# A convolution block on eight cores: image 2 stacked in two halves, and the mixing of images 2 to 14 gathered into one row of wide matmuls

## What was changed

Image 2 gets its stack as images 0 and 1 do, in two row halves that SyncE issues; GpSimd no longer issues DMAs for it. Loads of image 5 and half of image 6 go ahead of those halves, in place of later steps. The statistics and the normalisation of image 3 and of the next ones follow new lists: the chain for image 3 starts at step 5 (it was step 3), and its five chunks are normalised in steps 8 to 10 (they were in 6 to 8). The means of image 2 are taken at the last pass of chunk 1 and no longer in its middle. Each of images 2 to 14 is mixed in one go, 15 matmuls over the whole 128 columns after its fifth chunk and two more; its five additions follow in the same step of VectorE. `y_sb` has nine buffers and no longer six.

```diff
@@ -70,7 +70,7 @@
 XR = 10
 NR, ER = 2, 3
 YR, OR = 4, 3
-YS = 6
+YS = 9
 Y_SCALE = 16.0
 
 MIX_LAG = 3
@@ -80,13 +80,16 @@
 STORE_LAG = [15, 15, 15, 15, 15, 15, 15, 15, 15, 12, 10, 10, 7, 5, 4]
 
 
-NORMALISED = [10, 10, 10, 12, 13, 15, 15, 17, 19, 20, 22, 24, 25, 25]
+NORMALISED = [10, 10, 10, 12, 13, 15, 15, 15, 15, 17, 18, 20, 21, 23, 25]
 NORM_AHEAD = 11
-MEASURED = [15, 15, 15, 18, 20, 22, 24, 25, 26, 27, 28, 29]
-STATS_AHEAD = 18
-LOAD_AHEAD = 22
+MEASURED = [15, 15, 16, 17, 18, 19, 20, 21, 23, 25, 26, 28, 30]
+STATS_AHEAD = 19
+LOAD_AHEAD = 23
 FIRST = 3
-LOADED = 5
+LOADED = [(m, h) for m in range(1, 6) for h in range(2)] + [(6, 0)]
+
+
+IN_HALVES = 3
 
 
 
@@ -189,7 +192,7 @@
         lo_made = sem("lo_made")
         first_lo_made = sem("first_lo_made")
         stack_loaded = [sem(f"stack_loaded{s}") for s in range(ER)]
-        first_stacked = [[sem(f"first_stacked{m}_{h}") for h in range(2)] for m in range(2)]
+        first_stacked = [[sem(f"first_stacked{m}_{h}") for h in range(2)] for m in range(IN_HALVES)]
         rest_loaded = [sem(f"rest_loaded{s}") for s in range(ER)]
         y_made = sem("y_made")
         y_hi_made = sem("y_hi_made")
@@ -225,11 +228,11 @@
 
         def wait_stacked(eng, m):
 
-            if m < 2:
+            if m < IN_HALVES:
                 for h in range(2):
                     eng.wait_ge(first_stacked[m][h], 16 * COPIES)
             else:
-                n = m // ER + (1 if m % ER == 2 else 0)
+                n = m // ER
                 eng.wait_ge(stack_loaded[m % ER], 16 * COPIES * n)
                 eng.wait_ge(rest_loaded[m % ER], 16 * 2 * COPIES * n)
 
@@ -253,8 +256,14 @@
 
             return bass.AP(tensor=ap.tensor, offset=ap.offset, ap=list(ap.ap) + [[0, n]])
 
+
         def mixed_by(t):
-            return min(T, max(0, t + 1 - MIX_LAG))
+            n = min(T, max(0, t + 1 - MIX_LAG))
+            return n // NCH * NCH if 2 * NCH <= n < T - NCH else n
+
+
+        def added_by(t):
+            return mixed_by(t) if mixed_by(t) - mixed_by(t - 1) == NCH else mixed_by(t - 1)
 
         def stack_copy(eng, m, copy, part, done):
 
@@ -305,7 +314,7 @@
                 a, b = span(first, last)
                 b = min(b, SPAN)
                 sp.dma_start(stacked[copy:P - SLOTS + copy + 1:SLOTS, m, :, BASE + a:BASE + b],
-                             split[:, m, copy // 2, a:b]).then_inc(first_stacked[m][h], 16)
+                             split[:, m % NR, copy // 2, a:b]).then_inc(first_stacked[m][h], 16)
 
             for k, (first, last) in enumerate(PIECES):
                 a, b = ROW0[first] * HW, (ROW0[last] + ROWS[last]) * HW
@@ -326,8 +335,13 @@
             for h in range(2):
                 for copy in range(COPIES):
                     stack_first(1, copy, h)
+            for m, h in LOADED[-3:]:
+                load(m, h)
+            for h in range(2):
+                for copy in range(COPIES):
+                    stack_first(2, copy, h)
             for t in range(T + STORE_LAG[-1] + STORE_GAP):
-                for m in range(2, B):
+                for m in range(IN_HALVES, B):
                     if t == normalised_step(m) + 1:
                         for copy in range(COPIES):
                             stack_copy(sp, m, copy, 0, stack_loaded[m % ER])
@@ -336,9 +350,9 @@
                         if t == NCH * m + 2 + STORE_LAG[m] + STORE_GAP * h:
                             begun(t)
                             store(m, h)
-                for m in range(LOADED, B):
+                for m in range(1, B):
                     for h in range(2):
-                        if t == max(0, NCH * m - LOAD_AHEAD) + 2 * h:
+                        if (m, h) not in LOADED and t == max(0, NCH * m - LOAD_AHEAD) + 2 * h:
                             begun(t)
                             load(m, h)
 
@@ -411,7 +425,6 @@
                     first_normalise(t)
                 for t in range(NCH * m, NCH * (m + 1)):
                     low_part(t)
-            stack_rest(2)
             for t in range(3 * NCH, T):
                 low_part(t)
                 if t % NCH == NCH - 1:
@@ -689,7 +702,7 @@
 
             for t in range(T):
                 chain(t, 0)
-                for i in range(mixed_by(t - 2), mixed_by(t - 1)):
+                for i in range(added_by(t - 1), added_by(t)):
                     add_residual(i)
                 chain(t, 1)
                 for i in range(measured(t), measured(t + 1)):
@@ -698,7 +711,7 @@
                 if t > 0:
                     y_lo(t)
                 chain(t, 3)
-            for t in range(mixed_by(T - 2), T):
+            for t in range(added_by(T - 1), T):
                 add_residual(t)
 
         @block.tensor
@@ -706,15 +719,14 @@
             def conv(t):
 
                 m, c = divmod(t, NCH)
-                if m < 2:
+                if m < IN_HALVES:
                     if c in (0, 2):
                         pe.wait_ge(first_stacked[m][c // 2], 16 * COPIES)
                 else:
                     wait_stacked(pe, m)
                 wait(pe, y_lo_made, t + 1 - YR)
                 for k in range(PASSES):
-                    if k == PASSES // 2:
-                        statistics(t)
+                    statistics(t, k)
                     for j in range(TILES):
                         if j == TILES - 1:
                             off = (k // 3 - 1) * PITCH + k % 3 - 1
@@ -728,6 +740,16 @@
                             start=(k == 0), stop=(k == PASSES - 1))
                 mm.then_inc(y_made, 1)
 
+            def mix_image(m):
+                for t in range(NCH * m, NCH * (m + 1)):
+                    n = ROWS[t % NCH] * HW
+                    wait(pe, added, t + 1 - OR)
+                    pe.wait_ge(y_lo_made, t + 1)
+                    for k, (w, y) in enumerate(((0, 0), (0, 1), (1, 0))):
+                        mm = nc.tensor.matmul(out_ps[:, t % OR, 0:n], mix_w16[:, w, :], y_sb[:, t % YS, y, 0:n],
+                                              start=(k == 0), stop=(k == 2))
+                    mm.then_inc(mixed, 1)
+
             def mix(t):
                 n = ROWS[t % NCH] * HW
                 wait(pe, added, t + 1 - OR)
@@ -765,12 +787,12 @@
                     nc.tensor.matmul(out_ps[0:96, 0, 0:TILES * 120], stacked[:, ER - 1, 0, 0:96],
                                      stacked[:, ER - 1, :, 0:120], start=True, stop=True)
 
-            def statistics(t):
+            def statistics(t, k):
 
                 for m in range(2, B):
-                    if t == (1 if m == 2 else CHAIN_STEP[m] + 1):
+                    if (t, k) == ((1, PASSES - 1) if m == 2 else (CHAIN_STEP[m] + 1, PASSES // 2)):
                         means(m)
-                    if t == (2 if m == 2 else CHAIN_STEP[m] + 2):
+                    if (t, k) == (2 if m == 2 else CHAIN_STEP[m] + 2, PASSES // 2):
                         variances(m)
 
             pe.wait_ge(tables_loaded, 16)
@@ -785,8 +807,11 @@
 
                 if t == MIX_LAG:
                     pe.wait_ge(mix_made, 1)
-                for i in range(mixed_by(t - 1), mixed_by(t)):
-                    mix(i)
+                if mixed_by(t) - mixed_by(t - 1) == NCH:
+                    mix_image(mixed_by(t - 1) // NCH)
+                else:
+                    for i in range(mixed_by(t - 1), mixed_by(t)):
+                        mix(i)
             for t in range(mixed_by(T - 1), T):
                 mix(t)
```

## The program it belongs to

```python
# x: (128, 128, 48, 48) float32
def _gn(v, G=32, eps=1e-5):            # group norm: 4 channels x 48 x 48 pixels a group
    ...
    return ((g - m) / jnp.sqrt(s + eps)).reshape(v.shape)
# conv: depthwise taps, then a mix of channels
yc = _dwconv(xc, cen_tensor)                      # 32 channels, 3x3
yh = _dwconv(xh, dir_tensor[:, None, :])          # 24 channels, a row of 5
yv = _dwconv(xv, dir_tensor[:, :, None])          # 24 channels, a column of 5
yd1 = _dwconv(xd1, dir_tensor[:, :, None] * eye)  # 24 channels, a diagonal of 5
yd2 = _dwconv(xd2, dir_tensor[:, :, None] * eye[:, ::-1])
out_cen = mix(cen2cen, yc) + mix(par2cen, yh + yv) + mix(dia2cen, yd1 + yd2)
od_cen = mix(cen2dir, yc)
out_dirs = [od_cen + mix(dir2dir, t) for t in (yh, yv, yd1, yd2)]
...
x = x + conv(_gn(x), ...)
```

## Where the time went without the edit

| what | value |
|---|---|
| times of three runs | 234.96, 238.14, 241.34 us; median 238.14 us |
| the profiled execution | 238.36 us; span of its slowest core (core 1) 236.6 us |
| spans of the eight cores | 230.1 to 236.6 us |
| busy share of TensorE matmul, VectorE, ScalarE, GpSimd | 87%, 72%, 68%, 59% |
| chain that ended last | TensorE 72%, VectorE 9%, ScalarE 7%, issue 4%, DMA 3% |
| waits of TensorE for `y_ps` put down to issue | 4.6 us in 6 waits, longest 1.73 us |
| first convolution matmul | 23.34 us |
| DMA | 68.03 MB, mean 288 GB/s |

### Its profile

One profiled execution on the slowest core, in us unless ns is written; L12 is line 12 of the kernel. 1 busy time (PEld: TensorE's weight loads), 2 busy tenths in 40 slices (PEclk: granted clock), 3 DMA queues, 4 the chain that ended last, 5 costly groups with the idle time before them and its releaser, 6 DMA issues.

```text
span 236.6 us, 9727 instructions; the slowest of 8 cores (230.1 to 236.6 us)
## 1 busy us (share of the span) xinstructions
PE 206.8 (87%) x4130; PEld 166.0 (70%) x4130; DVE 171.5 (72%) x406; ACT 160.6 (68%) x253; POOL 140.3 (59%) x178
## 2 busy tenths in 40 slices
PE   0097779998899999979979999999999999999990
PEld 0054455896587687757748999979998868998660
DVE  4489788867888777885857878788888755545461
ACT  8152795699577777876767878788888878532320
POOL 9457877769933747565484767675767676620000
PEclk9999997999999999999999999999999999999998
DMA  7899984869778799999989799999996989397424
GB/s 140 269 313 313 294 325 128 269 247 294 272 240 280 281 302 329 337 328 374 266 269 369 270 347 359 346 358 288 386 348 261 372 324 372 118 364 268 202 111 167
DMA packets 21931, 68.03 MB, mean 288 GB/s; under 512 B 6016, under 2 KB 7936, under 8 KB 21888
## 3 DMA queue, kind: packets, MB, share of 16 engines
q1 hardware_dynamic: 15168, 54.50, 66.9%
q0 software_dynamic: 6720, 12.91, 16.3%
HBM read 19.05 MB, written 18.87 MB: 160 GB/s over the span
## 4 chain that ended last, share of the span: by engine, by line
PE 72%; DVE 9%; ACT 7%; issue 4%; DMA 3%; POOL 2%; SPq 1%; DVEq 0%; ACTq 0%; POOLq 0%
PE y_ps L725 53%; PE out_ps L738 17%; ACT split L438 3%; DMA images<-x 3%; DVE piece_stats L520 3%; ACT xn_piece L432 2%; ACT y_sb L454 1%; POOL stacked L269 1%; DVE split L604 1%; DVE y_sb L612 1%; DVE images L619 1%; POOL split L381 1%; SPq L312 1%; PE stat_ps L757 1%; PE stat_ps L749 0%
## 5 line engine op out<-in xcount | busy, mean ns | idle before, releaser
L725 PE MATMUL y_ps<-stacked,conv_w 128*32 128x480 f16 (+1 forms) x2880 | 173.8, 363 | 4.6 <-issue 4.6
L725 PEld LDWEIGHTS y_ps<-stacked,conv_w 128*32 128x32 f16 x2880 | 121.2, 97 | 28.9 <-issue 8.9
L381 POOL TENSOR_TENSOR split<-xn_piece,split 128x480 f16<-128x480 f32 (+1 forms) x75 | 76.8, 1033 | 56.4 <-ACT split L438 54.3
L454 ACT ACTIVATE y_sb<-y_ps,y_scale 128x480 f16<-128x480 f32 (+1 forms) x80 | 51.5, 643 | 53.3 <-PE y_ps L725 53.3
L612 DVE SCALAR_TENSOR_TENSOR y_sb<-y_ps,y_scale,y_sb 128x480 f16<-128x480 f32 (+1 forms) x80 | 55.5, 693 | 43.3 <-ACT y_sb L454 42.7
L738 PE MATMUL out_ps<-y_sb,mix_w 128*32 128x480 f16 (+1 forms) x960 | 74.0, 361 | 0.3 <-issue 0.2
L438 ACT ACTIVATE split<-images,norm_bias,norm_scale 128x480 f16<-128x480 f32 (+1 forms) x80 | 60.1, 761 | 2.7 <-DVE norm_bias L563 2.7
L432 ACT ACTIVATE xn_piece<-images,norm_bias,norm_scale 128x480 f32<-128x480 f32 (+1 forms) x71 | 53.9, 760 | 0.3 <-POOL split L381 0.3
L520 DVE BATCH_NORM_STATS2 piece_stats<-images 128x6 f32<-128x480 f32 (+1 forms) x80 | 49.3, 629 | 5.3 <-DMA images<-x 5.3
L738 PEld LDWEIGHTS out_ps<-y_sb,mix_w 128*32 128x32 f16 x960 | 44.3, 97 | 9.0 <-issue 1.2
L619 DVE SCALAR_TENSOR_TENSOR images<-out_ps,images 128x480 f32<-128x480 f32 (+1 forms) x80 | 49.9, 627 | 0.0
(11 more groups left out here) (40 smaller groups left out, 50.3 us busy)
## 6 DMA issues: line engine op xcount, KB each, us to landing
stacked<-split SPq DMA_DIRECT2D x42, 299.8 KB, 4.2
stacked<-split POOLq DMA_DIRECT2D x84, 149.9 KB, 4.8
images<-x SPq DMA_DIRECT2D x15, 720.0 KB, 7.7
out<-images SPq DMA_DIRECT2D x15, 720.0 KB, 7.4
images<-x SPq DMA_DIRECT2D x16, 432.0 KB, 7.8
out<-images SPq DMA_DIRECT2D x15, 432.0 KB, 7.5
stacked<-split SPq DMA_DIRECT2D x6, 375.0 KB, 4.4
stacked<-split SPq DMA_DIRECT2D x6, 224.5 KB, 3.9
```

The costliest lines, as they stand in the source:

```text
L381: nc.gpsimd.tensor_tensor(rows(split[:, m % NR, 1, :], at, ROWS[c]), xn(t).rearrange("p (r w) -> p r w", w=HW), rows(split[:, m % NR, 0, : ...
L454: nc.scalar.activation(y_sb[:, t % YS, 0, 0:n], y_ps[:, t % YR, 0:n], ACT.Identity, scale=y_scale[:, 0:1]).then_inc(y_hi_made, 1)
L725: mm = nc.tensor.matmul(y_ps[WIDE * j:WIDE * (j + 1), t % YR, 0:ROWS[c] * HW], conv_w16[:, j, k, :], rows(stacked[:, m % ER, j, :], BASE + ...
```

## A guess before measuring

TensorE was taken to bound the middle, busy for all of 144 to 156 us. Some 6 us gained early, less about 1 us at chunk 15, left about 5 us: 232.5 us, range 227.5 to 237.5 us.

## Measured

New time over old: 1.0442, so slower.

The kernel became slower: 247.89 us (median of four runs, 245.48 to 249.2) against 237.48 us before, a ratio of 1.0442 with a 95% interval of 1.0292 to 1.0592. The profiled execution took 249.2 us; its slowest core, core 2, spans 247.4 us, and the eight cores span 239.5 to 247.4 us. It is the longest of the four runs: in the others the mean span of the cores is 1.3 to 2.7 us shorter, so up to 2.7 us of what its trace shows may be its own.

What follows compares the result with a forecast made beforehand.

Steps and rivals of the forecast that it cites:

- The early chunks gain about 6 us: Before 70 us: shorter statistics waits (0.9 and 2.00 us), no clock drop (1.7), GpSimd time back (1.5); some 6 us.
- The 1.5 us for GpSimd's DMAs: From 48 to 60 us: part of GpSimd's 6 x 0.546 us on image 2's DMAs comes back, about 1.5 us.
- A wait of up to 4 us comes at chunk 15: Image 3, normalised two steps later, makes TensorE wait up to 4 us; partly covered by the early lead, costing about 1 us.
- the case for a slower time: 26 tile switches at 0.2 us, 4 us at chunk 15 with lowered clock: 242 us; slower by over 2%: chance 0.08.
- The row of mixes adds nothing: Middle: five mixes take about 3 us, additions of 0.63 us keep up with 0.60 us a mix; nothing added.
- TensorE is full in the middle: TensorE, busy for all of 144 to 156 us, carries the remaining gain of about 5 us to the end.

Runs made afterwards that it cites:

- narrow rows: Rows of mixes on four column tiles of 32, not the whole array, against the changed kernel with image 3 as before, 12 ahead, image 7 loaded early; ratio 1.0131.

## Review

### Why the prediction was wrong

The main cause of the slower time is late stacks. The row of five mixes stands just before the step in which each image's last chunk is normalised, so that the copies of its stack start 7.94 us after the row's start, where they start 3.21 us after it with one step more. After chunk 20 TensorE waits for 2.8 us at the first matmuls of the images (0.1 us before) and for 1.4 us more for statistics, as the next loads are issued late too. Normalising 12 chunks ahead and not 11, and nothing else, brought the changed kernel from 247.89 to 239.91 us (ratio to before 1.0442 and 1.0138), and the time from chunk 20 to 79 from 153.4 to 147.0 us (145.0 before). The other part is image 3, which the new lists normalise two steps later: with the change's mixing undone the kernel was still at 1.0279 of before, and with image 3 normalised as before, 12 chunks ahead and image 7 loaded in time, the mixing over the whole array kept, it was at 0.9998.

One run limits this account. With image 3 as before, still 11 ahead and image 7's load as in the change, the copies of later stacks started as late as in the change, but its profiled execution took 146.8 us from chunk 20 to 79. Its other three executions were longer, by 1.1 to 4.9 us in the mean of the cores. So copies that start this late cost much in one profiled execution and little in another. What makes the difference, DMA traffic or what the start of the kernel leaves behind, is not shown; that one step more takes the waits away is.

- *The early chunks gain about 6 us.* Mostly right: chunk 10 came 4.4 us sooner (50.4 us for 54.8). The waits for statistics fell from 1.28 and 2.00 us to 0.46 and 0.35 us and the clock stayed at 1.00 from 36 to 48 us, where five of eight cores had dropped to 0.86 to 0.88; these terms were priced at 4.6 us together. The 1.5 us for GpSimd's DMAs had not shown up by chunk 10.
- *A wait of up to 4 us comes at chunk 15 and eats about 1 us, as the lead covers it in part.* The mechanism was right, the size was not. The wait was 5.1 to 5.9 us on every core, 52 matmuls behind it took 5.34 us where they take 2.89 us later, and between chunks 10 and 15 the kernel went from 4.4 us ahead to 2.3 us behind: 6.7 us. The lead covered nothing, because image 3's last chunks are normalised only after chunk 10 has been convolved: a sooner chunk 10 brings the stack and its deadline forward alike. The half clock behind the wait stood only in the case for a slower time. The Trainium skill's page "TensorE: Matmul & The Clock Gate", section "HAM oscillation — how this bites in real kernels", describes waits for DMA after which TensorE starts again at its low clock; the trace agrees, with 0.72 granted from 60 to 72 us.
- *The row of mixes adds nothing.* This step failed, and it cost most. The 3 us of the row's matmuls and VectorE's additions were priced rightly: the row took 3.02 us, and no wait for the additions shows inside it. But the row is not free. From the first matmul of chunk 65 to that of chunk 70, and from there to chunk 75, where no statistics are due, five chunks with their mixes take 12.14 us on every core of the change, and 11.76 us on most cores before; for 13 rows that is an estimate of 4.9 us. And what the row moves was not looked at: ScalarE, GpSimd and SyncE work by TensorE's steps, and the step behind the row holds each image's last normalised chunk.
- *TensorE is full in the middle, so the start's gain reaches the end.* This was read from one window of 12 us. On the slowest core before, TensorE was full from 132 to 180 us, but not from 84 to 132 us (10.27 us of 12 from 96 to 108 us). In the change it was busy for 10.48 us of 12 from 144 to 156 us on its slowest core, so the middle did not carry the start's gain on but lost more.
- *The way to a slower time: 26 turns at 0.2 us, and 4 us at chunk 15, 242 us.* Both halves came, in other sizes. The wait was longer than 4 us, and the 5.2 us for the turns compare with the 4.9 us estimated above, of which narrow rows give most back: at chunks 65 to 75 their five chunks take some 11.85 us where nothing waits. In the time this does not show: with stacks in time, narrow rows ended 1.1 us sooner in the profiled executions, and the times did not get shorter (1.0131, 0.9909 to 1.0353, against 0.9998). The Trainium skill's page "TensorEngine Tiling (Array Packing)", section "Key Properties", says that a change of the tiling mode drains TensorE; the weight loads agree, with pauses of 0.41 and 0.32 us at the two turns of a row.

With 12 ahead an undisturbed image takes 12.5 us, where those of the change take 12.2 to 12.4 us and those of before 12.0 us. What it takes more than the quickest of the change stands in its second chunk, 2.16 us from first matmul to first matmul against 1.92 us: the small matmuls for the group means wait there for VectorE's channel statistics, which end at 133.10 us on core 4, and start at 133.16 us. That the changed kernel with image 3 as before, 12 ahead and image 7 loaded in time only equals the one before rests in part on this and on the rows.

### What to carry to other kernels

When work is gathered into a burst on the engine that paces the others, list what the other engines do in the step right behind the burst: whatever has a deadline there (here the last piece of a buffer that a DMA must still carry) should stand ahead of it. A lead gained early helps a transfer only if the transfer's start does not move with it. An experiment that puts back a list of steps should be read for its phase against the burst first: two of these runs moved a small matmul behind it and measured that.

### What the runs showed that was not expected

- The slowest core decides, and the spread of the cores changes with the slack: in the five runs of the kernel before that count in the last comparison, the fastest core spanned 227.3 to 228.5 us and the slowest 233.3 to 236.3 us, while the changed kernel with image 3 as before, 12 chunks ahead and image 7 loaded early had all cores between 232.8 and 236.3 us in ten runs. Its mean core is slower than before (234.5 us against some 232 us), its time equal.
- DMA was as busy with 12 ahead as with 11 (a share of 1.00 to 1.02 from 84 to 168 us on core 4) and the convolution did not wait once after chunk 15 there. A full DMA share alone was no limit.
- Most of what the convolution waited for before the change was not a stack. On seven of eight cores it stopped in the middle of chunk 25, after 23 matmuls, and in the change on six cores in chunk 46, after five, where the program has no wait. With 12 ahead none of these stops is left. Their cause is open.
